# Latent attention of a Perceiver block: order of the queue work at the end of each attention unit, and the type of the shift-row products

## The edit

On TensorE, the sum's product with ones of unit u-1 is issued ahead of the value products of unit u, and no longer behind its own unit's (the last unit still issues its own at the end). On ScalarE, both rounds' high parts come before the copy of the queries and of the shift row into `Qm`. The shift row is made by an fp32r product with an fp32r identity, and no longer by an fp32 transpose; `mt` is fp32r. On VectorE, the quotient's first half stays ahead of the first round's low parts, and the second half goes behind the maxima of the four early score products.

```diff
--- before.py
+++ after.py
@@ -363,7 +363,8 @@
         KTlo = [sb(f"KTlo{i}", [P, KPAD], F32R) for i in range(2)]
         Q = [[sb(f"Q{i}{j}", [P, HEADS, SEQ], F32R) for j in range(2)] for i in range(2)]
         Qm = [sb(f"Qm{i}", [P, QW], F32R) for i in range(2)]
-        mt = sb("mt", [P, 4, P])
+        mt = sb("mt", [P, 4, P], F32R)
+        identr = sb("identr", [P, P], F32R)
         nm = sb("nm", [P, 4, 4])
 
         PT = [sb(f"PT{i}", [P, KT - 1, QW]) for i in range(2)]
@@ -469,7 +470,7 @@
 
             pe.wait_ge(s_m, u + 1)
             for k in range(4):
-                last = pe.transpose(psE[1][:, k * P:(k + 1) * P], mt[:, k, :], ident[:, :])
+                last = pe.matmul(psE[1][:, k * P:(k + 1) * P], mt[:, k, :], identr[:, :], start=True, stop=True)
             last.then_inc(s_mT, 1)
 
         def exponents(pe, u, qt, kt):
@@ -597,8 +598,11 @@
                     if more:
                         pe.wait_ge(s_ex, KT * u + KT - 2)
                         shift_rows(pe, u + 1)
+                    if not (isinstance(u, int) and u == 0):
+                        sum_spread(pe, u - 1, (qt - 1) % QB)
                     values(pe, u, qt, ahead)
-                    sum_spread(pe, u, qt)
+                    if not more:
+                        sum_spread(pe, u, qt)
 
 
                 for qt in range(QB):
@@ -660,14 +664,11 @@
                         more = not (last and qt == QB - 1)
                         for kt in range(KT):
                             exps(u, qt, kt)
+                        for n, r in enumerate(rounds_of(qt, last)):
+                            misc(R0 + 2 * u + n, *r, (psM, psE[2])[n])
                         if more:
                             act.wait_ge(s_mhi, rounds_before(u))
                             high_queries((qt + 1) % QB)
-                        for n, r in enumerate(rounds_of(qt, last)):
-                            if n == 1:
-                                shift_row(u + 1, (qt + 1) % QB)
-                            misc(R0 + 2 * u + n, *r, (psM, psE[2])[n])
-                        if more and not rounds_of(qt, last):
                             shift_row(u + 1, (qt + 1) % QB)
                 turn(0, False)
                 with act.Fori(1, TURNS - 1) as i:
@@ -677,7 +678,8 @@
             @block.vector
             def _(dve):
                 dve.memset(ones[:, :], 1.0)
-                dve.memset(mt[:, :, :], 0.0)
+                dve.memset(mt[:, :, :].bitcast(F32), 0.0)
+                dve.tensor_copy(identr[:, :], ident[:, :])
                 for t in range(2):
                     dve.memset(KThi[t][:, KEYS:KPAD].bitcast(F32), 0.0)
                     dve.memset(KTlo[t][64:P, :].bitcast(F32), 1.0)
@@ -716,9 +718,9 @@
                         dve.wait_ge(s_mT, u)
                     dve.tensor_reduce(mt[:, :, 64:65], nm[:, :, :], AX.X, ALU.max, negate=True).then_inc(s_m, 1)
 
-                def quotient(u, qt, b):
-
-                    for half in range(2):
+                def quotient(u, qt, b, halves=(0, 1)):
+
+                    for half in halves:
                         q, h = slice(half * P, half * P + P), 4 * (qt % 2) + 2 * half
                         if half == 0:
                             dve.wait_ge(s_pv, u + 1)
@@ -743,10 +745,11 @@
                         u = i * QB + qt
                         if not (last and qt == QB - 1):
                             maxima(u + 1, 4, 16)
-                        if not (isinstance(u, int) and u == 0):
-                            quotient(u - 1, qt - 1, i * BODY + (qt - 1) // 2)
                         todo = rounds_of(qt, last)
                         ahead = not (last and qt >= QB - 2)
+                        done = () if isinstance(u, int) and u == 0 else (u - 1, qt - 1, i * BODY + (qt - 1) // 2)
+                        if done:
+                            quotient(*done, (0,))
                         if todo:
                             misc(R0 + 2 * u, *todo[0], psM)
                         if ahead:
@@ -755,6 +758,8 @@
                             misc(R0 + 2 * u + 1, *todo[1], psE[2])
                         if ahead:
                             maxima(u + 2, 2, 4)
+                        if done:
+                            quotient(*done, (1,))
                 turn(0, False)
                 with dve.Fori(1, TURNS - 1) as i:
                     turn(i, False)
```

## The program it belongs to

```python
b, s, _ = hidden_q.shape
l = kv_c.shape[1]
q_hk = (hidden_q @ Wq.T).reshape(b, s, H, K)
q_big = jnp.einsum('bshk,hkq->bshq', q_hk, w_kc_q)
sin, cos = _rope_tables(l, D_C, kv_c.dtype)
kv_rope = kv_c * cos[None] + _rotate_half(kv_c) * sin[None]
q_r = jnp.einsum('bshq,hqr->bhsr', q_big, W_qr)
k_r = jnp.einsum('bld,hdr->bhlr', kv_rope, W_kr)
scores = jnp.einsum('bhsr,bhlr->bhsl', q_r, k_r)
attn = jax.nn.softmax(scores, axis=-1)
ctx_c = jnp.einsum('bhsl,bld->bhsd', attn, kv_rope)
ctx_lat = jnp.einsum('bhsd,hkd->bshk', ctx_c, w_kc_kv)
out = ctx_lat.reshape(b, s, H * K) @ Wo.T
return out
```

## Where the time went without the edit

| what | value |
|---|---|
| median of 3 runs | 1556.41 us |
| the profiled execution | 1555.9 us, span 1554.2 us |
| busy over the span: PE / PEld / DVE / ACT / POOL | 87% / 64% / 59% / 45% / 56% |
| from 150 to 660 us (510 us): PE / DVE / ACT / POOL busy | 495.81 / 366.48 / 332.53 / 441.60 us |
| granted TensorE clock from 150 to 660 us | 1.00 |

### One profiled run, no edit

The page is one execution under the profiler, slowest core; times in us unless marked ns, Lnnn a source line. Parts: engine busy times, 40 slices in busy tenths (PEclk is TensorE's granted clock), DMA queues, the critical chain, the costliest instruction groups (busy, mean ns, idle before and its releaser), DMA issues. The chain is left out here.

```text
span 1554.2 us, 21439 instructions
## 1 busy us (share of the span) xinstructions
PE 1348.8 (87%) x7256; PEld 992.1 (64%) x7256; DVE 914.6 (59%) x1675; ACT 693.4 (45%) x1318; POOL 876.7 (56%) x588
## 2 busy tenths in 40 slices
PE   6699999999999999986658999976736479999998
PEld 5477767776777776663336888862432348888886
DVE  4767777777777777317964333356768953333333
ACT  1466666666666666402224333323326033333332
POOL 2188888888888888716223555527301025555553
PEclk8799999999999999998879999998977669999999
DMA  8000000000000000000002343310000023443441
GB/s 260 11 12 12 12 12 12 12 12 14 12 12 12 11 12 1 1 1 28 0 25 87 112 118 114 108 42 0 1 28 0 0 76 105 119 113 100 118 117 56
DMA packets 48991, 73.68 MB, mean 47 GB/s; under 512 B 29628, under 2 KB 31932, under 8 KB 48480
## 3 DMA queue, kind: packets, MB, share of 16 engines
q1 hardware_dynamic: 48896, 72.47, 16.4%
HBM read 71.07 MB, written 1.38 MB: 47 GB/s over the span
## 5 line engine op out<-in xcount | busy, mean ns | idle before, releaser
L710 DVE TENSOR_REDUCE la_nm<-la_psS 128x1 f32<-128x400 f32 (+1 forms) x512 | 287.9, 574 | 131.7 <-PE la_psS L465 106.9
L647 ACT ACTIVATE la_PT<-la_psE 128x512 f32<-128x512 f32 x384 | 228.1, 599 | 192.8 <-PE la_psE L489 177.4
L543 POOL TENSOR_TENSOR la_PS<-la_PS,la_PT 128x1024 f32<-128x1024 f32 x128 | 303.5, 2371 | 14.2
L1259 POOL TENSOR_TENSOR f_hlo<-f_h,f_hhi 128x512 fp32r<-128x512 f32 x116 | 149.8, 1291 | 249.1 <-ACT f_hhi L1407 249.1
L1463 DVE TENSOR_TENSOR f_t<-f_psU,f_cw 128x512 f32<-128x512 f32 x116 | 80.2, 692 | 299.4 <-PE f_psU L1291 299.2
L1407 ACT ACTIVATE f_hhi<-f_h 128x512 fp32r<-128x512 f32 x116 | 73.3, 632 | 272.3 <-DVE f_h L1468 272.3
L465 PE MATMUL la_psS<-la_KThi,la_Q 128*128 128x400 f32 (+1 forms) x512 | 176.9, 368 | 15.8 <-ACT la_KThi L620 7.8
L501 PE MATMUL la_psV<-la_PT,KV 128*64 128x256 f32 x1536 | 186.1, 385 | 0.4 <-ACT la_PT L647 0.4
L488 PE MATMUL la_psE<-la_Q,la_KThi 128*128 128x512 f32 (+1 forms) x416 | 167.6, 403 | 1.8 <-issue 1.8
L489 PE MATMUL la_psE<-la_Qm,la_KTlo 128*128 128x512 f32 (+1 forms) x416 | 164.2, 395 | 0.0
L501 PEld LDWEIGHTS la_psV<-la_PT,KV 128*64 128x64 f32 x1536 | 102.7, 136 | 63.4 <-issue 21.8
(11 more groups left out here) (308 smaller groups left out, 2528.9 us busy)
## 6 DMA issues: line engine op xcount, KB each, us to landing
f_cw<-f_combine SPq DMA_DIRECT2D x88, 256.0 KB, 3.9
f_Wraw<-in_f_stream SPq DMA_DIRECT2D x58, 384.0 KB, 4.3
raw<-in_ctx SPq DMA_DIRECT2D x16, 384.0 KB
lw_wq<-in_wq SPq DMA_DIRECT2D x1, 2048.0 KB, 18.3
lw_wo<-in_woT SPq DMA_DIRECT2D x1, 2048.0 KB, 21.9
f_cw<-f_combine SPq DMA_DIRECT2D x4, 448.0 KB, 3.6
lw_wkcq<-in_wkcqT SPq DMA_DIRECT2D x1, 1536.0 KB, 13.2
f_cw<-f_combine SPq DMA_DIRECT2D x4, 384.0 KB, 3.4
```

Source lines behind the costliest of these rows:

```text
L543: pool.tensor_tensor(s[:, 1:3, :], s[:, 1:3, :] if n else t[:, 0:2, :], t[:, 2 + 2 * n:4 + 2 * n, :], ALU.add).then_inc(s_add, 1)
L647: act.activation(weights_of(qt, kt), psE[kt % 3][0:rows(kt), :], ACT.Exp).then_inc(s_ex, 1)
L710: dve.tensor_reduce(nm[:, k, c:c + 1], psS[c % 2][:, 0:min(b, KEYS) - a], AX.X, ALU.max).then_inc(s_mx, 1)
L1259: pool.tensor_tensor(hlo[blk][:, :], h[blk][:, :], hhi[blk][:, :].bitcast(F32), ALU.subtract).then_inc(s_hlo, 1)
```

## Measured

About level: a run takes 0.21% more time than it did.

The changed kernel takes 1558.45 us (median of 20 runs, 1555.35 to 1560.87), the kernel before 1554.80 us in the runs beside it (20 runs, 1552.21 to 1557.54): a ratio of 1.0021 with a 95% interval of 1.0012 to 1.0029. It is slower by some 3.6 us. The forecast was 8 us faster.

What follows compares the result with a forecast made beforehand. TensorE was taken to bound the latent attention, idle only a few per cent from 150 to 660 us. The terms -8 - 3 - 6 + 9 summed to -8 us, for 1548.5 us, range 1539 to 1557 us.

Steps and rivals of the forecast that it cites:

- the shift row's term: Four shift-row transposes on TensorE, 0.60 us a unit: fp32r products estimated to save a third, 0.2 us in 32 units, -6 us.
- the wait for low queries: TensorE's early scores in units with a round of queries: wait grows from about 0.24 to about 0.9 us, 14 units, +9 us.
- strongest way to the other side: fp32r products save nothing, low-query wait grows by more than 1 us: about 1562 us; slower by over 0.2% had chance 0.15.
- The wait for high keys: TensorE's early scores waiting for ScalarE's high parts, 0.52 us each: should vanish in all 15 units with keys, -8 us.
- The wait for GpSimd's sum: TensorE's product with ones no longer waits for GpSimd's sum, 2.3 us in the stretch: about -3 us over the stage.
- The quotient's second half behind the early maxima: On VectorE, the quotient's second half falls where there is slack and costs nothing.

## Afterwards

### Why the prediction was wrong

**The main cause.** The change is slower since the product with ones, moved ahead of the value products, starts the quotient's first half late, and the low parts of the next queries (what is left of them beside their high fp32r parts) stand behind that half on VectorE. TensorE's early scores, the four score products among the value products, wait for these low parts in the odd units, which make new queries (the even ones make new keys): 15.0 us in 14 units after the change, 1.9 us in 8 before. That +13.1 us cancels every gain of the change. Shown by one exchange: the changed kernel with these low parts ahead of the first half, and all else alike, took 1540.23 us in place of 1558.45 us, 0.9907 (0.9890 to 0.9925) of the kernel before, and its wait was gone.

The waits of PE over the whole attention, 60 to 680 us (us in total, times, longest), before:

```profile
PE la_psS L465 <- ACT la_KThi L620: 7.8, 15, 0.5
PE la_psV L517 <- POOL la_PS L546: 6.2, 3, 3.9
...
PE la_psS L465 <- DVE la_Q L701: 1.9, 8, 0.2
```

and after:

```profile
PE la_psS L466 <- DVE la_Q L703: 15.0, 14, 1.2
PE la_psV L518 <- POOL la_PS L547: 3.6, 1, 3.6
```

Of the 11.7 us between the forecast (-8 us) and the outcome (+3.7 us), the shift row's term makes 6 us and the wait for low queries 4 us; the rest, 1.7 us, lies in the smaller terms and perhaps in a stretch at a lower clock (below). The prediction's strongest way to the other side, in which the fp32r products save nothing and this wait grows by more than 1 us, is nearly what came.

**The wait for low queries, forecast at +9 us: the mechanism right, the size too small.** The prediction named the chain (ones, reciprocal, multiplication, low parts) and put its growth at 0.66 us in each of 14 units; it measured 13.1 us, 0.94 us a unit. Two steps failed. In one unit with queries, from the end of the product with ones (324.71 us) to the first early score product (327.60 us), the chain takes 2.89 us, as forecast; but the first value products are on the engine before the product with ones ends, and only 1.72 us of the chain are covered by them, not the 1.95 us that they showed as busy before. So the wait is 1.16 us in 8 units and 0.96 us in 6, where 0.9 us was forecast: 2.4 us in all. And the 0.24 us that were taken off as already waited for stood in only 8 of the 14 units: 1.5 us.

**The shift row by fp32r products, forecast at -6 us: nothing.** This is the step that failed by most. The prediction guessed that a third of 0.60 us would be saved, with no row that showed such a product. The four took 0.64 us. In either form each of the four is one recorded instruction with one weight load (128 of each for 32 units), so there was no second record to save, as an ordinary fp32 product would have had; the row of the four transposes before, `x4`, showed that already. The load grew, from 141 to 192 ns (the middle of three figures, the median), before and after:

```profile
L472 PEld LDWEIGHTS la_psE<-ident,la_mt x128: 138/141/230, 68.8 to 639.4; 128*128 128x128 f32 x128
L473 PEld LDWEIGHTS la_psE<-la_identr,la_mt x128: 186/192/333, 68.3 to 643.1; 128*128 128x128 f32 x128
```

With the fp32 transposes put back, the units with keys were 18.70 us long and those with queries 18.77 us, against 18.65 and 18.77 us. The Trainium skill, "TensorE: Matmul & The Clock Gate", section "Back-to-back issue gap", says that in a stream of load and product pairs the spacing is set by both operations, and gives about 81 ns for 128 columns. The spacing here is above that figure: 0.11 us from start to start among the four transposes and 0.11 to 0.12 us among the four fp32r products (the four take 0.60 and 0.64 us, one alone 0.27 and 0.28 us). The loads' share in it is not shown: they grew by 51 ns and the spacing by at most 0.01 us, and the fp32 products of the query rounds, whose loads take 191 to 192 ns too, also come 0.11 us apart (eight records in 1.05 us).

**The wait for high keys, forecast at -8 us: right in sum, though ScalarE's new order alone did not give it.** All 7.8 us of it vanished, and the 13 intervals behind units with keys fell from 19.31 to 18.65 us, 0.66 us each. In the kernel before, ScalarE's new order alone took this wait away too and gained only 1.8 us: the product with ones, behind its own unit's value products, then waited for GpSimd's sum, 9.3 us in 12 waits in place of 6.2 us in 3. In that kernel, and in the changed one with the product with ones put back, units with keys kept 19.13 to 19.19 us; with both moves they took 18.65 us. Whether the moved product with ones would do without ScalarE's new order was not run: it lets TensorE reach this wait some 1 us later, and the wait was 0.52 us.

**The wait for GpSimd's sum, forecast at -3 us: right**, 2.6 us less; what remains is the last unit's. The quotient's second half behind the early maxima was forecast to cost nothing, and the waits for maxima stayed at 1.1 us in 5.

**The balance.** A unit's length is read from one unit's shift row products to the next one's, over 13 undisturbed units of each kind. In the profiled executions, from the shift row of unit 1 to that of unit 31, the change costs 561.72 - 558.05 = 3.67 us, near the 3.65 us of the medians. The whole profiled executions do not show it (spans of 1554.2 us before, 1553.6 us after): outside these 30 intervals the second took 4.3 us less, and why is open, so the medians and the intervals are what counts. Units with keys give 13 x 0.66 = 8.5 us, units with queries take 13 x 0.96 = 12.5 us, the first interval gives 1.55 us (unit 0's product with ones has moved behind it), the last two give 1.3 us (0.52 us of it a wait for high keys, 0.43 us one for GpSimd's sum), and the interval over the loop's back edge takes 2.55 us.

Of these 2.55 us about 1.6 us, over the 0.96 us of its kind, belong to a stretch in which TensorE ran at its lower clock. The busy times from 373.3 to 376.8 us (stretch, its length, PE, PEld, DVE, ACT, POOL, granted clock, DMA share, GB/s), after:

```profile
373.30:376.80 3.50, 3.50 (x10) 2.99 (x10) 1.79 (x4) 2.05 (x4) 0.00 (x0) 0.51 0.29 63
```

and with the fp32 transposes put back:

```profile
373.30:376.80 3.50, 3.28 (x14) 2.65 (x15) 1.88 (x4) 2.23 (x4) 0.00 (x0) 1.00 0.55 124
```

In the first the granted clock is 0.51, near the 1.2 GHz level; ahead of it stand a wait of 1.16 us for low queries and, 5.4 us behind that, 1.84 us of idle time at the loop's edge. With the fp32 transposes put back the same waits stand there, the clock stays at 1.00, and this interval takes 20.90 us in place of 22.35 us. So the fall did not follow from these waits each time; how many of the 20 runs had it is open. It is not the main cause: without its 1.6 us the change would still cost some 2 us in the attention (an estimate, 3.67 - 1.6).

### What to carry to other kernels

Work moved ahead on the engine that sets the end also moves what it releases: follow its consumer on the other engine, and see what stands behind that consumer in program order. Here the same moves were 0.21% slower or 0.93% faster by the order of two groups on VectorE, which was busy for 59% of the time. And a wait that is removed pays in full only if the next wait behind it is removed as well (here GpSimd's sum: 7.8 us of waits gone, 1.8 us gained).

### What was not expected of the hardware

An fp32r product of 128 columns with its own weights was no quicker than an fp32 transpose (0.64 and 0.60 us for four), and its weight load was slower, 192 against 141 ns. Behind 1.84 us of idling TensorE's granted clock was 0.51 over a stretch of 3.5 us in one execution, and 1.00 in one of a kernel that differs in the shift row's products alone and had the same idle time.
